# Input loads ahead of V's weights, V's products by quarters, and the front's instruction lists reordered

### What does this kernel compute?

```python
x = x + layernorm(attention(layernorm(x), qkv_w, proj_w, proj_b))       # 8192 x 2048, 32 heads of 64
x = x + layernorm(ffn(layernorm(x), weight, gamma, beta, ln_w, ln_b))   # sign(weight), times max|weight|
# attention: each query sees the keys of a window of 16 tokens (8 before it, 7 after it)
# V is layernorm(x) @ qkv_w[4096:].T, a product of 8192 x 2048 by 2048 x 2048
```

### What was edited?

The halo's two loads come first on SP's queue and wait for nothing; they fill 16 adjacent partitions, so that no memset of the tile comes before them. GpSimd's queue gets x1, x2, x3, then quarters of group 0's weights between x4, x5, x6, and x7, x8 and group 1 last. The memset of `Vt` goes from DVE to POOL. ScalarE applies the normalization of tiles 0, 5 and 7, and runs one small Exp at its start. The products of V's items 0 to 7 are cut into quarters of 4, and those of several items are taken between the transposes; VectorE's and ScalarE's lists are written out in a matching order. TensorE's wait for all 56 copies into `Vt` goes from ahead of the attention loop to its first `values`. SP's loads of the masks, the projection's bias and the first FFN strips still come when all tiles are applied.

```diff
@@ sync
+            q.dma_start(out=xhalo[0:8, :], in_=x_hbm[0:8, :]).then_inc(x_in[0], 16)
+            q.dma_start(out=xhalo[8:16, :], in_=x_hbm[OWN + HALO:OWN + 2 * HALO, :]).then_inc(x_in[0], 16)
             q.dma_start(out=ident[:], in_=ident_in).then_inc(ident_in_sem, 16)
-            q.wait_ge(halo_zero, 1)
-            q.dma_start(out=xhalo[0:8, :], in_=x_hbm[0:8, :]).then_inc(x_in[0], 16)
-            q.dma_start(out=xhalo[64:72, :], in_=x_hbm[OWN + HALO:OWN + 2 * HALO, :]).then_inc(x_in[0], 16)
-            q.wait_ge(applied, 9)
+            q.wait_ge(*x_applied(7))
+            q.wait_ge(*x_applied(8))
@@ gpsimd
                 if u >= 6:
-                    g_.wait_ge(applied, u - 4)
+                    g_.wait_ge(*x_applied(u - 5))
...
+            def load_quarter(i):
+                c0 = i * 4 * NB
+                g_.dma_start(out=vwbf[:, c0:c0 + 4 * NB], in_=v_w[0][:, c0:c0 + 4 * NB]).then_inc(vq_in[i], 16)
...
             load_x(1)
-            load_v(0, 0, 0, HALFW)
             load_x(2)
-            load_v(1, 0, HALFW, FULLW)
-            for u in range(3, 9):
-                load_x(u)
-            load_v(2, 1, 0, FULLW)
+            load_x(3)
+            load_quarter(0)
+            load_x(4)
+            load_quarter(1)
+            load_x(5)
+            load_quarter(2)
+            g_.memset(Vt[:], 0.0).then_inc(vt_clear, 1)
+            load_x(6)
+            load_quarter(3)
+            load_x(7)
+            load_x(8)
+            load_v(1)
...
             g_.wait_ge(mask_in[1], 16)
+            g_.wait_ge(vt_made, 56)
@@ tensor
+            def v_part(n, i):
+
+                v_tile(n, 4 * i, 4 * i + 4)
...
-                elif n == 0:
-                    t.wait_ge(vw_in[1], 16)
+                if n == 0:
+                    t.wait_ge(vq_in[k0 // 4], 16)
...
                 t.wait_ge(p_ev, g + 1)
-                if g:
+                if g == 0:
+                    t.wait_ge(vt_made, 56)
+                else:
...
             x_transposes(1)
-            for n in range(len(V_ITEMS)):
+            x_transposes(2)
+            v_part(0, 0)
+            x_transposes(3)
+            v_part(1, 0)
+            v_part(0, 1)
+            v_part(1, 1)
+            v_part(2, 0)
+            v_part(2, 1)
+            x_transposes(4)
+            v_part(0, 2)
...
+            x_transposes(7)
+            v_part(5, 2)
+            v_part(5, 3)
+            v_part(6, 0)
+            x_transposes(8)
+            v_part(6, 1)
+            v_part(6, 2)
+            v_part(7, 0)
+            v_part(6, 3)
+            v_part(7, 1)
+            v_part(7, 2)
+            v_part(7, 3)
+            for n in range(8, len(V_ITEMS)):
                 if V_ITEMS[n][1] == 8:
                     v_halos(n)
-                    continue
-                v_tile(n, 0, 8)
-                if n + 2 <= 8:
-                    x_transposes(n + 2)
-                v_tile(n, 8, 16)
+                else:
+                    v_tile(n, 0, 16)

             t.wait_ge(padded, 4)
-            t.wait_ge(vt_made, 56)
@@ scalar
+            def x_apply(u):
+                rows = x_rows(u)
+                s.wait_ge(var_ready, u + 1)
...
+                if u >= 2:
+                    s.wait_ge(half_tx, 2 * (u - 2) + 2)
+                s.activation(ls(u)[0:rows, :], xs(u), AF.Identity, scale=mvc(u, 2)[0:rows],
+                             bias=mvc(u, 3)[0:rows]).then_inc(applied_s, 1)
+
+            s.wait_ge(consts, 3)
+            s.activation(warm[:], warm[:], AF.Exp)
+            x_apply(0)
+            x_copy(0)
+            x_rstd(1)
...
@@ vector
-            v.memset(xs(0), 0.0).then_inc(halo_zero, 1)
             v.memset(epsv[:], EPS).then_inc(consts, 1)
             v.memset(eps2[:], EPS * EPS).then_inc(consts, 1)
-            v.memset(Vt[:], 0.0).then_inc(vt_clear, 1)
-            for u in range(9):
-                x_stats(u)
-                if u:
-                    x_copy(u - 1)
-                if u >= 2:
-                    v.wait_ge(half_tx, 2 * (u - 2) + 2)
-                v.wait_ge(rstd_ready, u + 1)
-                v.tensor_scalar(ls(u), xs(u), mvc(u, 0), mvc(u, 2), ALU.subtract, ALU.mult).then_inc(applied, 1)
-                if u in (4, 6, 8):
-                    v_copy(u - 4)
+            v.memset(warm[:], 0.0).then_inc(consts, 1)
+            x_stats(0)
+            x_stats(1)
+            x_copy(0)
+            x_stats(2)
+            x_apply(1)
+            x_apply(2)
+            x_stats(3)
...
+            x_apply(6)
+            v_copy(0)
+            v_copy(2)
+            x_stats(7)
+            x_copy(6)
+            x_stats(8)
+            v_copy(4)
+            x_copy(7)
+            x_apply(8)
             x_copy(8)
```

More of the change, by code:

```diff
@@ L39 @@
 QUERIES = 2 * KWIN
+ACT_APPLIES = (0, 5, 7)
 LEAD = 3
@@ L82, in build_program @@
     at_small = base
-    at_attn = at_small + 2592
+    at_attn = at_small + 2624
     at_lnp = at_attn + 32 * OWN
@@ L109, in build_program @@
     projb = place("projb", D, F32, at_lnp)
+    warm = place("warm", 1, F32, at_small + 2592)
     fin = place("fin", 16, F32, at_small + 2528)
@@ L114, in build_program @@
     xbuf4 = place("xbuf4", D, F32, at_f + 40960)
-    xhalo = place("xhalo", D, F32, at_f + 51840)
+    xhalo = place("xhalo", D, F32, at_f + 51840, rows=2 * HALO)
     lnbf = place("lnbf", 2 * D, BF16, at_wp + 24576)
@@ L160, in build_program @@
     ident_in_sem = sem("ident_in")
-    halo_zero = sem("halo_zero")
     consts = sem("consts")
@@ L166, in build_program @@
     rstd_ready = sem("x_rstd_ready")
-    applied = sem("x_applied")
+    applied_v = sem("x_applied_v")
+    applied_s = sem("x_applied_s")
     half_tx = sem("x_half_transposed")
@@ L170, in build_program @@
     tx_s = sem("x_evacuated_s")
-    vw_in = [sem(f"v_w_in{i}") for i in range(5)]
+    vq_in = [sem(f"v_w_quarter_in{i}") for i in range(4)]
+    vw_in = [sem(f"v_w_in{ng}") for ng in range(1, 4)]
     tile_mm = sem("v_tile_mm")
@@ L184, in xs, with x_rows, x_applied @@
         return xbuf[:, slot * D:(slot + 1) * D] if slot < 3 else (xbuf3 if slot == 3 else xbuf4)[:]
+    def x_rows(u):
+        return 2 * HALO if u == 0 else 128
+    def x_applied(u):
+        count = len([i for i in range(u + 1) if (i in ACT_APPLIES) == (u in ACT_APPLIES)])
+        return (applied_s if u in ACT_APPLIES else applied_v), count
     def ls(u):
@@ L193, in x_evac @@
         src = tpx[half].rearrange("p (k c) -> p k c", c=128)
-        parts = [(0, 0, 8), (64, 8 + OWN, 8)] if u == 0 else [(0, 8 + 128 * (u - 1), 128)]
+        parts = [(0, 0, 8), (8, 8 + OWN, 8)] if u == 0 else [(0, 8 + 128 * (u - 1), 128)]
         return [(lnT3[:, half * 8:(half + 1) * 8, do:do + wd], src[:, :, so:so + wd]) for so, do, wd in parts]
@@ L437, in load_x, with load_v @@
                 if u >= 6:
-                    g_.wait_ge(applied, u - 4)
+                    g_.wait_ge(*x_applied(u - 5))
                 g_.dma_start(out=xs(u), in_=x_hbm[HALO + 128 * (u - 1):HALO + 128 * u, :]).then_inc(x_in[u], 16)
-            def load_v(i, ng, c0, c1):
-                g_.dma_start(out=vwbf[:, (ng % 2) * FULLW + c0:(ng % 2) * FULLW + c1],
-                             in_=v_w[ng][:, c0:c1]).then_inc(vw_in[i], 16)
+            def load_quarter(i):
+                c0 = i * 4 * NB
+                g_.dma_start(out=vwbf[:, c0:c0 + 4 * NB], in_=v_w[0][:, c0:c0 + 4 * NB]).then_inc(vq_in[i], 16)
+            def load_v(ng):
+                g_.dma_start(out=vwbf[:, (ng % 2) * FULLW:(ng % 2 + 1) * FULLW], in_=v_w[ng]
+                             ).then_inc(vw_in[ng - 1], 16)
             def load_strip(n):
@@ L469, in _ @@
                     g_.wait_ge(tile_mm, 9)
-                    load_v(3, 2, 0, FULLW)
+                    load_v(2)
                     load_strip(0)
@@ L474, in _ @@
                     g_.wait_ge(tile_mm, 17)
-                    load_v(4, 3, 0, FULLW)
+                    load_v(3)
                     load_strip(2)
@@ L531, in x_transposes @@
             def x_transposes(u):
-                t.wait_ge(applied, u + 1)
+                t.wait_ge(*x_applied(u))
+                rows = x_rows(u)
                 for half in range(2):
@@ L537, in x_transposes @@
                         kc = half * 8 + k8
-                        last = t.transpose(tpx[half][:, k8 * 128:(k8 + 1) * 128],
-                                           ls(u)[:, kc * 128:(kc + 1) * 128], ident[:])
+                        last = t.transpose(tpx[half][:, k8 * 128:k8 * 128 + rows],
+                                           ls(u)[0:rows, kc * 128:(kc + 1) * 128], ident[0:rows, 0:rows])
                     last.then_inc(half_tx, 1)
@@ L548, in v_tile @@
                 if k0 == 0:
-                    if vt == 0:
-                        t.wait_ge(vw_in[0 if ng == 0 else ng + 1], 16)
+                    if vt == 0 and ng:
+                        t.wait_ge(vw_in[ng - 1], 16)
                     t.wait_ge(tx_v, min(vt + 1, 8) + 1)
```

(114 more changed lines are left out.)

### What did one profiled run look like?

The page is one execution under the profiler, slowest core; times in us unless marked ns, Lnnn a source line. Parts: engine busy times, 40 slices in busy tenths (PEclk is TensorE's granted clock), DMA queues, the critical chain, the costliest instruction groups (busy, mean ns, idle before and its releaser), DMA issues.

```text
span 691.8 us, 13015 instructions; the slowest of 8 cores (688.5 to 691.8 us)
## 1 busy us (share of the span) xinstructions
PE 633.5 (92%) x3736; PEld 340.4 (49%) x3792; DVE 429.9 (62%) x805; ACT 338.4 (49%) x1018; POOL 236.1 (34%) x391
## 2 busy tenths in 40 slices
PE   0599999998999999999999998999999998898993
PEld 0344444445566666666666665444454444343441
DVE  6797301112667777777777777323698758877665
ACT  0222110101678888888888888602444415444333
POOL 2012232121767766666667777400001000000000
PEclk9999999999999999999999999999999999999997
DMA  8994959930336666656666663970634595653553
GB/s 195 279 245 118 187 86 158 172 65 1 62 64 124 127 128 130 124 126 125 126 125 124 125 122 77 166 186 18 195 122 153 177 294 152 200 181 123 164 200 122
DMA packets 18101, 98.06 MB, mean 142 GB/s; under 512 B 2274, under 2 KB 2274, under 8 KB 11490
## 3 DMA queue, kind: packets, MB, share of 16 engines
q0 software_dynamic: 10656, 67.11, 44.0%
q1 hardware_dynamic: 7378, 30.12, 16.7%
HBM read 114.00 MB, written 16.78 MB: 189 GB/s over the span
## 4 chain that ended last, share of the span: by engine, by line
PE 76%; issue 8%; DVE 8%; ACT 3%; DMA 3%; POOL 1%; DVEq 0%; ACTq 0%; SPq 0%; POOLq 0%
PE bank L596 32%; PE bank L658 22%; PE bank L557 13%; DVE bnst L872 3%; PE bank L612 2%; PE bank L620 2%; PE bank L631 2%; DMA bet<-bias_bc 2%; DMA xhalo<-x_shard 1%; DVE ymid L1030 1%; ACT junk L861 1%; DVE fbuf L986 1%; PE bank L722 1%; PE bank L573 1%; PE bank L621 0%
## 5 line engine op out<-in xcount | busy, mean ns | idle before, releaser
L596 PE MATMUL bank<-lnT,wbf 128*128 128x347 bf16 (+2 forms) x1249 | 244.5, 337 | 3.6 <-POOL Vt L484 2.0
L596 PEld LDWEIGHTS bank<-lnT,wbf 128*128 128x128 bf16 x1280 | 122.8, 98 | 85.8 <-issue 2.5
L798 ACT ACTIVATE tstrip<-tstrip,soft 128x144 f32<-128x144 f32 x256 | 102.9, 403 | 37.8 <-DVE soft L966 36.8
L456 POOL TENSOR_TENSOR tstrip<-tstrip,maskb 128x288 f32<-128x288 f32 x128 | 93.5, 731 | 78.3 <-DVE tstrip L904 78.1
L557 PE MATMUL bank<-vwbf,lnT 128*128 128x512 bf16 x499 | 113.1, 383 | 6.0 <-ACT lnT L731 5.2
L658 PE MATMUL bank<-Wp,attnT 128*128 128x512 bf16 x500 | 113.7, 382 | 1.2 <-DVE attnT L961 0.6
L658 PE MATMUL bank<-Wf,attnT 128*128 128x512 fp8e4 x512 | 114.1, 385 | 0.0
L904 DVE TENSOR_TENSOR tstrip<-bank,maskm 128x288 f32<-128x288 f32 x128 | 58.2, 454 | 51.4 <-PE bank L612 50.9
L557 PEld LDWEIGHTS bank<-vwbf,lnT 128*128 128x128 bf16 x512 | 49.5, 98 | 66.4 <-issue 10.3
L658 PEld LDWEIGHTS bank<-Wf,attnT 128*128 128x128 bf16 x512 | 50.8, 100 | 61.4 <-issue 3.7
L658 PEld LDWEIGHTS bank<-Wp,attnT 128*128 128x128 bf16 x512 | 50.0, 99 | 59.0 <-issue 2.6
(11 more groups left out here) (109 smaller groups left out, 713.0 us busy)
## 6 DMA issues: line engine op xcount, KB each, us to landing
fwstage<-ffn_wt SPq DMA_DIRECT2D x32, 512.0 KB, 6.1
wbf<-qk_strips POOLq DMA_DIRECT2D x32, 512.0 KB, 5.8
xbuf<-x_shard POOLq DMA_DIRECT2D x8, 1024.0 KB, 13.9
Wp<-proj_wt POOLq DMA_DIRECT2D x4, 2048.0 KB, 32.0
xre<-x_shard POOLq DMA_DIRECT2D x8, 1024.0 KB, 8.4
y_scratch<-abuf POOLq DMA_DIRECT2D x8, 1024.0 KB, 5.7
ybuf<-y_scratch SPq DMA_DIRECT2D x8, 1024.0 KB, 8.4
out<-fbuf POOLq DMA_DIRECT2D x7, 1024.0 KB, 10.4
```

What stands on the lines that cost most here:

```text
L456: g_.tensor_add(ts3(g)[:, 2 * i:2 * i + 2, :], ts3(g)[:, 2 * i:2 * i + 2, :], window(maskb, g, i)).then_inc(biased, 1)
L596: last = t.matmul(qkbanks[gg % 3][:, 0:wd], wslot(2 * ph + is_k)[:, kc * 128:(kc + 1) * 128], lnT[:, kc * TOK + c0:kc * TOK + c0 + wd], st ...
L798: last = s.activation(ts3(m)[:, u, :], ts3(m)[:, u, :], AF.Exp, bias=neg_max(m)[:, u:u + 1], accum_out=total(m)[:, u:u + 1])
```

### How long did it take before?

| | before |
|---|---|
| time, median of 3 runs | 693.56 us (692.74 to 693.9) |
| time of the profiled execution | 693.35 us |
| span of its slowest core | 691.8 us (688.5 to 691.8 over the cores) |
| PE busy | 633.5 us (92%) |
| DVE, ACT, POOL busy | 429.9 us (62%), 338.4 us (49%), 236.1 us (34%) |
| chain that ended last | PE 76%, issue 8%, DVE 8%, ACT 3%, DMA 3% |
| V's products (line 557) in that chain | 13% |

### What was predicted before the run?

The prediction took TensorE to bound the kernel nearly everywhere, with VectorE pacing the front. From 693.6 us it subtracted 10 us for the front and 1.5 us for the Vt wait, about 682; forecast 682.3 us, range 678 to 688 us.

### Faster or slower?

Run time went down by 1.6%.

The kernel takes 682.12 us (median of 4 runs, 680.79 to 683.37) against 693.29 us (median of 4, 692.74 to 693.9) before: a ratio of 0.9838, 95% interval 0.9813 to 0.9864. The profiled execution took 680.79 us, the span of its slowest core is 679.3 us.

What follows compares the result with a forecast made beforehand.

Steps and rivals of the forecast that it cites:

- VectorE paces the front, and its start is what the change buys.: Front: VectorE, about 5 us per tile, sets the pace; the change lets it begin at 5 to 8 us instead of 13.77.
- Three applies leave VectorE, about 4 us.: Front: three applies no longer run on VectorE, which saves it about 4 us, besides the 7 us memset of Vt.
- Tile 8 is applied at about 47 us.: Front, last tile: applied at about 47 us instead of 61, so TensorE could start group 1 at about 55 us.
- Group 1's weights land near 58.5 us and set the first item.: End of front: group 1's weights land between 54 and 61 us, likeliest near 58.5, so 10 us are gained.
- A cap by DMA: End of front: saturated DMA engines, shared with SP's loads from about 47 us, limit the possible 13.6 us gain to 10 us.
- Of the 2.0 us wait for Vt about 1.5 us goes.: Ahead of attention: about 1.5 us of TensorE's 2.0 us wait for Vt disappears.
- What follows is TensorE's and moves up whole.: After the front and the wait for Vt: the rest is TensorE's work and simply starts earlier by the whole gain.
- The way to the other side: Front: late quarters and tiles, slow products, group 1 landing at 68 us or later give 694 to 696 us; slower 0.03.

### Why was the prediction right in its time, and where its reasons were not?

**The main cause.** The forecast was 682.3 us, and the kernel takes 682.12 us. It is 11.2 us faster (682.12 against 693.29 us) because TensorE, which bounds it, gets through the front 9.7 us earlier (first item that needs group 1's weights at 58.96 us instead of 68.66 us, medians of eight cores) and no longer waits 2.0 us for the copies into `Vt` ahead of attention; together that is 11.7 us, 0.5 us more than the times show. On the slowest cores the 9.5 us of the front split into 6.7 us by which V's first product comes earlier (22.72 against 29.40 us) and 2.8 us by which the stretch from there to group 1 is shorter (36.4 against 39.2 us). The front's part comes from no single edit. With the early start of VectorE given to the old kernel by itself, the time was 692.10 us, 1.2 us less than before. With the changed kernel's loads put back in the old order it was 691.47 us; with the old late start put back, 688.10 us; with TensorE's old list put back, 701.08 us. Each piece removed from the change costs 6 to 19 us, so their costs do not add up to the 11.2 us. The load order is a condition for the front's whole gain: without it group 1's first item starts at 69.3 us (median of eight cores), later than before, and the 1.8 us that stay are about the wait for `Vt`. The early start carries about two thirds of the front's gain: without it group 1's first item starts at 65.8 us, 2.9 us earlier than before instead of 9.7, and 5.2 of the 11.2 us stay, with the 2.0 us of the wait for `Vt` among them. TensorE's new list is a condition as well, but the run with the old list kept VectorE's and ScalarE's new ones, so its 19 us are not the list's alone. What the lists of VectorE and ScalarE bring by themselves was not tried.

**"VectorE paces the front, and its start is what the change buys."** Right for the kernel before, half right for the change. The halo's statistics were expected 5 to 8 us into the kernel and began at 4.89 us, 8.9 us earlier. Up to V's first product VectorE still sets the pace: it is busy for 9.73 of the 10 us from 10 to 20 us, and TensorE waits 4.7 us for its apply of tile 1 and 2.6 us for its copy of that tile. The step passed over is that an early VectorE needs tiles: in the old kernel with the early start, VectorE waited 4.6 us for tile 3's load and started on it at 29.29 us, against 29.72 us before, and group 1's first item came only 1.7 us earlier (median of eight cores). The loads' order turned the start into gain. The prediction had x1 to x3 down by about 13 us and said so, but priced it nowhere.

**"Three applies leave VectorE, about 4 us."** Two of the three (tiles 5 and 7, 2.7 us) were worth nothing at the margin: with them put back on VectorE the kernel took 682.36 us. Behind V's first product VectorE is no longer the pace; it stood idle for loads and for TensorE between tiles. The third, the halo's, stands where VectorE still paces, and its return was not tried; in the old kernel with the early start it took 3.72 us on VectorE, beside GpSimd's memset, so it may be worth more than its share of the 4 us.

**"Tile 8 is applied at about 47 us."** It was applied at 51.3 us (before: 61 us). This term was too favourable by 4 us. What was missed is that the tiles behind V's first product are no longer limited by VectorE's 5 us each. The chain that released TensorE last, over the first 62 us, has in its early part not VectorE but a weight quarter under way, issued at 5.38 us and landed 26.65 us later; from 32 us on it goes to and fro between TensorE, ScalarE and VectorE, by the places that copies and applies have in their fixed lists (start, duration, what):

```profile
5.38 26.65 DMA vwbf<-v_w
...
32.17 4.48 PE bank L585 x20
```

Nor did tile 8 set the time of group 1's first item: TensorE came to its transposes at 52.13 us, 0.8 us after it was applied, and had not waited for it.

**"Group 1's weights land near 58.5 us and set the first item."** The time of the item came out (59.0 us), the reason did not. The weights landed at 56.7 us on the slowest core, inside the forecast 54 to 61 us but 2.5 us before they were needed, and no wait for them exists in its trace. What stands there is TensorE's own work. From V's first product on, 128 products at 0.216 us and six sets of 16 transposes at 0.89 us make 27.6 + 5.3 = 33.0 us, and the stretch took 36.4 us: 1.0 us of it are waits and about 1.7 us is the slow pace at its start (its first 4 products took 1.71 us, later ones 0.86 us; its first 16 transposes 1.71 us, later ones 0.89 us), which leaves 0.7 us unaccounted for. The stretch was 35.8 to 36.4 us in all five kernels with the new list, however early or late it began: 22.72 + 36.4, 30.31 + 35.8, 33.56 + 36.1. Two errors cancelled here, and that the number came out is luck. Without the weights the sum would have started group 1 at about 55 us, from tile 8's apply and the 8 us behind it. It left out that TensorE's own 33.0 us of work from V's first product on ends at 55.7 us at the earliest, and at 59.2 us with its slow start and its waits. A cap by DMA that did not bind stood in for these 4 us. SP's loads, expected to share the DMA engines with group 1 from 47 us on, began at 51.4 us and did not make it late either.

**"Of the 2.0 us wait for Vt about 1.5 us goes."** All of it went: no wait of TensorE is left from 66 to 220 us. With the wait alone put back the kernel took 685.13 us, 3.0 us more, of which 2.0 us is the wait, and on four of eight cores 1.7 us more is the products behind it at a lower granted clock (13.63 us against 11.95 us for the same 65). What makes up the measured 1.0 us above the wait is open, since cores without that fall were nearly as late as the slowest. The trace of the kernel before shows the wait without that fall on all eight cores, so the credit for the change here is 2.0 us.

**"What follows is TensorE's and moves up whole."** Right: from the first product of Q and K to the end it took 534.3 us before and 533.5 us after.

**The way to the other side.** For a slower kernel, 694 to 696 us, the prediction named late weight quarters that meet TensorE's fixed order. In the changed kernel such a wait came to 0.6 us. The danger was real for another list: with TensorE's old one it waited twice for 7 us on weight quarters, products behind the second wait ran at a granted clock of 0.50, and group 1's first item came at 79.86 us, 11 us later than before the change.

### What carries over to other kernels?

In a front with several producers, an earlier start is worth only what the next input's landing allows: read when each of the first three tiles lands before pricing the start. Loads reordered for one engine need the consumer's list cut to the order of arrival in the same step, since a list that asks for the last part early can lose more than the reordering gives (701.08 us with TensorE's old list, against 693.29 us before the change). Once a stretch of the bottleneck engine is nearly gapless, its end is the start of its first real instruction plus a constant, here 36 us; look for what stands ahead of that instruction and leave the rest.

### What did the runs show of the hardware that was not expected?

- **A small load behind a big one.** The halo's two loads of 64 KB were issued by SP at 3.4 and 3.8 us, behind GpSimd's first loads, and their data let VectorE go at 13.77 us in the kernel before, and 12.81 us in the changed kernel with the old start. Issued at 1.06 and 1.50 us, ahead of them or beside them, they let it go at 4.89 us. So 2.3 us of later issue cost 8 to 9 us. The Trainium skill, "DMA: Bandwidth & Descriptors", section "Queues, rings and completion order", says that an engine goes round-robin over its queues packet by packet; by that rule alone the late loads would not have been expected to wait 9 us. The traces show the wait, not what makes it.
- **A short wait can cost TensorE's clock or not.** Behind the same 2.0 us wait the first 65 products of Q and K took 11.95 us on all eight cores of the kernel before, and 13.63 us on four of eight cores in two other kernels: the changed one with the wait put back, and the old one with the early start. In both it is cores 4 to 7. On the slowest core of the changed kernel with the wait the granted clock is 0.50 (1.2 GHz) from 150 to 152 us, behind the wait, and back at 1.00 (2.4 GHz) from 154 us. The Trainium skill, "TensorE: Matmul & The Clock Gate", section "What's actually happening", says that the half rate is the default and activity releases it; these rows agree with it. Why these cores fall and the others do not stays open.
- **The record's clock in the first microseconds.** In the changed kernel the first 4 products of V take 1.7 us, 0.43 us each, and later ones 0.216 us, while the granted clock of that window reads 1.00:

```profile
22.00:26.00 4.00, 4.00 (x28) 2.88 (x27) 3.90 (x8) 1.01 (x1) 1.07 (x2) 1.00 1.01 240
```

- **An apply beside a GpSimd memset.** The apply of the halo took 3.72 us for 16 partitions while GpSimd cleared `Vt` (5.38 to 12.37 us, in the old kernel with the early start), and 1.35 us for 128 partitions elsewhere. The statistics beside the same memset kept their usual 0.67 us each. The apply ended at 13.45 us, 1.1 us after the memset, as if it had stood behind it. The Trainium skill, "SBUF — State Buffer", section "SBUF: two separate sides", says that certain VectorE operations and GpSimd share a pair of ports that one instruction holds to its end while the other blocks; these rows agree, though the cause was not tried by itself. It put the next tile's work off by 2.4 us, but the wait for tile 3's load came behind it.
